# A combining stage, two norms, a projection and a turning stage of a graph layer in one stage of five groups of tiles

### What does this kernel compute?

```python
    # _L0_ffn_ref
    topk_vals, topk_idx = jax.lax.top_k(gate_logits, TOP_K)
    topk_w = jax.nn.softmax(topk_vals, axis=-1)
    ...
    out = jnp.einsum('ted,te->td', y, combine)
    ...
    # _L1_gnn_ref
    xn = _layernorm(x, ln1_g, ln1_b)
    ...
            q = (xn @ Wq + bq).reshape(n, H, DH)
            k = (xn @ Wk + bk).reshape(n, H, DH)
            v = (xn @ Wv + bv).reshape(n, H, DH)
    ...
    x = x + _L0_ffn_ref(_layernorm(x, axis=-1)[None], ...)[0]
    xn = _layernorm(x, axis=-1)
    x = x + _L1_gnn_ref(xn, edge_attr_64, edge_weight, edge_index, ...) + _L1_mix_ref(xn[None], ...)[0]
```

### What does the change do?

`stage_combine`, the norms "n2" and "n5", `stage_project` and "n2t" are replaced by one stage, `stage_merge`. It walks over five groups of five tiles. VectorE combines, norms and norms again a group, and between these steps adds the biases to the projections of the group before it. TensorE turns a group's `xn` (kept in `sh.xt` by ScalarE), turns its second norm tile by tile, and projects each tile from a small buffer `cols` that ScalarE fills with gain and shift applied. SyncE stores k and v of a tile as before, and spills `sh.x` and `sh.xn` group by group, in ten transfers where there were two. Weights and biases are loaded at the start of the stage. `sh.q` and `sh.work` are allocated earlier, and the semaphores are cleared ahead of the stage. The gather on GpSimd is unchanged (16 buffers).

```diff
--- before
+++ after
-def stage_combine(nc, sh):
+def stage_merge(nc, sh, ln_gain, ln_shift, w, bq, bk, bv):
...
+        rows = sb("rows", [P, B, D])
...
+        cols = sb("cols", [P, 2, KB, P])
+        kv = sb("kv", [P, 4, KV])
+        turned = ps("turned", [P, 2, 512])
+        again = ps("again", [P, 2, 512])
+        out = ps("out", [P, 2, 2, 512])
...
+            @block.sync
+            def _(sp):
+                sp.dma_start(w_s[:, :, :], w).then_inc(loaded, 16)
+                sp.dma_start(affine[:, 0, :], ln_gain).then_inc(loaded, 16)
+                sp.dma_start(affine[:, 1, :], ln_shift).then_inc(loaded, 16)
+                for n, v in enumerate((bq, bk, bv)):
+                    sp.dma_start(b_s[:, n * D:(n + 1) * D], v.partition_broadcast(P)).then_inc(loaded, 16)
+
+                def send(t):
+                    sp.wait_ge(kept, t + 1)
+                    sp.dma_start(sh.kv_d[t * P:(t + 1) * P, :], kv[:, t % 4, :]).then_inc(stored[t % 4], 16)
+
+                for g in range(TG + 1):
+                    a = slice(g * TU, (g + 1) * TU)
+                    if g >= 1:
+                        send((g - 1) * TU)
+                    if g < TG:
+                        sp.wait_ge(x_ready, g + 1)
+                        sp.dma_start(sh.x_d[:, a, :], sh.x[:, a, :]).then_inc(sh.spilled, 16)
+                    if g >= 1:
+                        send((g - 1) * TU + 1)
+                        send((g - 1) * TU + 2)
+                    if g < TG:
+                        sp.wait_ge(rows_ready[0], TU * (g + 1))
+                        sp.dma_start(sh.xn2_d[:, a, :], sh.xn[:, a, :]).then_inc(sh.spilled, 16)
+                    if g >= 1:
+                        send((g - 1) * TU + 3)
+                        send((g - 1) * TU + 4)
+                for q in range(4):
+                    sp.wait_ge(stored[q], 16 * len(range(q, NT, 4)))
...
+            @block.tensor
+            def _(pe):
+                def turn(t):
+                    pe.wait_ge(rows_ready[0], t + 1)
+                    if t >= 2:
+                        pe.wait_ge(turn_kept, t - 1)
+                    for k in range(KB):
+                        last = pe.transpose(turned[:, t % 2, k * P:(k + 1) * P], sh.xn[:, t, k * P:(k + 1) * P],
+                                            sh.ident[:, :])
+                    last.then_inc(turn_ready, 1)
+
+                def turn_again(t):
+                    pe.wait_ge(rows_ready[1], t + 1)
+                    if t >= 2:
+                        pe.wait_ge(again_kept, t - 1)
+                    for k in range(KB):
+                        last = pe.transpose(again[:, t % 2, k * P:(k + 1) * P], sh.work[:, t, k * P:(k + 1) * P],
+                                            sh.ident[:, :])
+                    last.then_inc(again_ready, 1)
+
+                def project(t):
+                    pe.wait_ge(again_kept, t + 1)
+                    if t >= 2:
+                        pe.wait_ge(kept, t - 1)
+                    for a, z in ((0, 2 * D), (2 * D, 3 * D)):
+                        for k in range(KB):
+                            last = pe.matmul(out[:, t % 2, a // (2 * D), 0:z - a], cols[:, t % 2, k, :],
+                                             w_s[:, k, a:z], start=(k == 0), stop=(k == KB - 1))
+                    last.then_inc(prod, 1)
+
+                pe.wait_ge(loaded, 96)
+                for g in range(TG):
+                    for t in range(g * TU, (g + 1) * TU):
+                        turn(t)
+                    turn_again(g * TU)
+                    for t in range(g * TU, (g + 1) * TU):
+                        if t + 1 < (g + 1) * TU:
+                            turn_again(t + 1)
+                        project(t)
+
+            @block.scalar
+            def _(act):
+                act.wait_ge(loaded, 96)
+                for g in range(TG):
+                    a = slice(g * TU, (g + 1) * TU)
+                    for n in range(2):
+                        act.wait_ge(var_ready[n], g + 1)
+                        act.activation(std[:, n, a], var[:, n, a], ACT.Sqrt).then_inc(std_ready[n], 1)
+                    for t in range(g * TU, (g + 1) * TU):
+                        act.wait_ge(turn_ready, t + 1)
+                        act.activation(sh.xt[:, :, t * P:(t + 1) * P],
+                                       turned[:, t % 2, 0:D].rearrange("p (k n) -> p k n", k=KB), ACT.Copy).then_inc(turn_kept, 1)
+                    for t in range(g * TU, (g + 1) * TU):
+                        act.wait_ge(again_ready, t + 1)
+                        if t >= 2:
+                            act.wait_ge(prod, t - 1)
+                        for k in range(KB):
+                            last = act.activation(cols[:, t % 2, k, :], again[:, t % 2, k * P:(k + 1) * P], ACT.Identity,
+                                                  bias=affine[:, 1, k:k + 1], scale=affine[:, 0, k:k + 1])
+                        last.then_inc(again_kept, 1)
+
             @block.vector
             def _(dve):
-                for n in range(2 * NT):
-                    t, j = n // 2, n % 2
-                    dve.wait_ge(gathered[n % B], past[n % B] + 16 * (n // B + 1))
-                    if j == 1:
-                        dve.drain()
-                    dve.scalar_tensor_tensor(out=sh.x[:, t, :], in0=rows[:, n % B, :], scalar=sh.pair[:, t, j:j + 1],
-                                             in1=sh.x[:, t, :], op0=ALU.mult, op1=ALU.add).then_inc(used, 1)
+                def combine(t):
+                    for j in range(2):
+                        n = 2 * t + j
+                        dve.wait_ge(gathered[n % B], past[n % B] + 16 * (n // B + 1))
+                        if j == 1:
+                            dve.drain()
+                        last = dve.scalar_tensor_tensor(out=sh.x[:, t, :], in0=rows[:, n % B, :],
+                                                        scalar=sh.pair[:, t, j:j + 1], in1=sh.x[:, t, :],
+                                                        op0=ALU.mult, op1=ALU.add).then_inc(used, 1)
+
+                def biases(t):
+                    dve.wait_ge(prod, t + 1)
+                    if t >= 4:
+                        dve.wait_ge(stored[t % 4], 16 * (t // 4))
+                    dve.tensor_tensor(sh.q[:, t, :], out[:, t % 2, 0, 0:D], b_s[:, 0:D], ALU.add)
+                    dve.tensor_tensor(kv[:, t % 4, 0:D], out[:, t % 2, 0, D:2 * D], b_s[:, D:2 * D], ALU.add)
+                    dve.tensor_tensor(values[:, t % 4, :, 0:DH], out[:, t % 2, 1, 0:D].rearrange("p (h d) -> p h d", h=H),
+                                      b_s[:, 2 * D:3 * D].rearrange("p (h d) -> p h d", h=H), ALU.add).then_inc(kept, 1)
+
+                def measure(n, of, g):
+                    tiles = range(g * TU, (g + 1) * TU)
+                    for t in tiles:
+                        dve.bn_stats(stats[:, n, t, :], of[:, t, :])
+                    dve.drain()
+                    for t in tiles:
+                        dve.bn_aggr(mean_var[:, n, t, :], stats[:, n, t, :])
+                    dve.drain()
+                    a = slice(g * TU, (g + 1) * TU)
+                    dve.tensor_scalar(var[:, n, a], mean_var[:, n, a, 1], EPS, None, ALU.add).then_inc(var_ready[n], 1)
+
+                def norm(n, to, of, g):
+                    a = slice(g * TU, (g + 1) * TU)
+                    dve.wait_ge(std_ready[n], g + 1)
+                    dve.reciprocal(rstd[:, n, a], std[:, n, a])
+                    dve.drain()
+                    for t in range(g * TU, (g + 1) * TU):
+                        dve.tensor_scalar(to[:, t, :], of[:, t, :], mean_var[:, n, t, 0:1], rstd[:, n, t:t + 1],
+                                          ALU.subtract, ALU.mult).then_inc(rows_ready[n], 1)
+
+                for q in range(4):
+                    dve.memset(values[:, q, :, DH:VW], 1.0)
+                dve.wait_ge(loaded, 96)
+                for g in range(TG):
+                    t, b = g * TU, (g - 1) * TU
+                    for u in range(3):
+                        combine(t + u)
+                    if g >= 1:
+                        biases(b)
+                    for u in range(3, TU):
+                        combine(t + u)
+                    dve.drain().then_inc(x_ready, 1)
+                    if g >= 1:
+                        biases(b + 1)
+                    measure(0, sh.x, g)
+                    if g >= 1:
+                        biases(b + 2)
+                    norm(0, sh.xn, sh.x, g)
+                    dve.drain()
+                    measure(1, sh.xn, g)
+                    if g >= 1:
+                        biases(b + 3)
+                    norm(1, sh.work, sh.xn, g)
+                    if g >= 1:
+                        biases(b + 4)
+                for t in range((TG - 1) * TU, NT):
+                    biases(t)
...
-                    sp.wait_ge(spilled, 16 * (2 + KB * TG))
```

(59 more changed lines are left out.)

### What does the profiler show before the change?

The page is one execution under the profiler, slowest core; times in us unless marked ns, Lnnn a source line. Parts: engine busy times, 40 slices in busy tenths (PEclk is TensorE's granted clock), DMA queues, the critical chain, the costliest instruction groups (busy, mean ns, idle before and its releaser), DMA issues. The chain is left out here.

```text
span 4173.5 us, 62571 instructions
## 1 busy us (share of the span) xinstructions
PE 3092.1 (74%) x13267; PEld 2399.9 (58%) x13268; DVE 2297.8 (55%) x5155; ACT 1688.2 (40%) x3836; POOL 1947.1 (47%) x1857
## 2 busy tenths in 40 slices
PE   2587777777777389418645999999999998369594
PEld 1466666666654168415424777777777776246362
DVE  5244343333445100243567999999999997821414
ACT  1333333333341023111214777777777775132221
POOL 2477777777730410310107676666666664300101
PEclk9777777777877589759867999999999999679797
DMA  5455555555510156422016777777777775100000
GB/s 156 153 144 142 144 146 143 142 142 145 146 48 1 57 185 211 138 94 76 0 36 202 213 219 216 212 216 219 216 216 215 214 220 155 39 20 0 21 0 33
DMA packets 347042, 552.78 MB, mean 132 GB/s; under 512 B 169815, under 2 KB 230755, under 8 KB 343093
## 3 DMA queue, kind: packets, MB, share of 16 engines
q0 software_dynamic: 114432, 353.45, 29.8%
q1 hardware_dynamic: 232289, 197.83, 16.5%
q10 hardware_dynamic: 260, 0.80, 0.1%
HBM read 489.26 MB, written 63.83 MB: 133 GB/s over the span
## 5 line engine op out<-in xcount | busy, mean ns | idle before, releaser
L2239 POOL DMA_INDIRECT store<-kv_d,flash_index x832 | 893.2, 1074 | 401.1 <-issue 227.3
L814 POOL DMA_INDIRECT agg_rows<-xn_d,agg_index x832 | 792.0, 952 | 321.0 <-issue 224.5
L839 ACT ACTIVATE agg_rows<-agg_rows,weight_of 128x256 f32<-128x256 f32 x832 | 368.4, 499 | 607.6 <-DMA agg_rows<-xn_d,agg_index 605.8
L989 PE MATMUL agg_sums<-agg_rows,agg_member 128*128 128x257 f32 x1664 | 512.0, 475 | 134.3 <-DVE agg_member L918 129.9
L989 PEld LDWEIGHTS agg_sums<-agg_rows,agg_member 128*128 128x128 f32 x1664 | 396.7, 244 | 231.3 <-issue 99.8
L925 DVE TENSOR_TENSOR acc<-acc,agg_sums 128x257 f32 x416 | 176.5, 424 | 587.8 <-PE agg_sums L989 500.5
L2264 PE MATMUL flash_query<-q,flash_mem_t 128*128 x1664 | 410.8, 390 | 50.3 <-DVE store L2472 40.0
L2277 PE MATMUL flash_sums<-store,flash_member 128*128 128x264 f32 x1664 | 424.1, 388 | 2.2 <-DVE store L2537 2.2
L2264 PEld LDWEIGHTS flash_query<-q,flash_mem_t 128*128 128x128 f32 x1664 | 311.9, 192 | 103.1 <-issue 62.5
L981 PE MATMUL agg_edge<-agg_we,agg_feats 65*128 65x32 f32 x1664 | 274.7, 335 | 112.2 <-DMA agg_feats<-in_ef_t_dram 112.2
L2277 PEld LDWEIGHTS flash_sums<-store,flash_member 128*128 128x128 f32 x1664 | 314.3, 191 | 60.0 <-issue 2.4
(11 more groups left out here) (409 smaller groups left out, 4756.4 us busy)
## 6 DMA issues: line engine op xcount, KB each, us to landing
expert_w<-in_L_ffn_W_dram SPq DMA_DIRECT2D x64, 512.0 KB, 4.5
agg_feats<-in_ef_t_dram SPq DMA_DIRECT2D x52, 512.0 KB, 6.9
flash_goal<-goal_d SPq DMA_DIRECT2D x52, 512.0 KB, 4.2
agg_rows<-xn_d,agg_index POOLq DMA_INDIRECT x832, 2.8
ep_d<-agg_ep SPq DMA_DIRECT2D x52, 256.0 KB, 3.1
store<-kv_d,flash_index POOLq DMA_INDIRECT x832, 4.3
flash_ep<-ep_d SPq DMA_DIRECT2D x416, 32.0 KB
flash_flags<-flags_d SPq DMA_DIRECT2D x416, 32.0 KB
```

The lines of the kernel that those rows point to most:

```text
L814: pool.indirect_dma_start(rows[:, q, 0:D], None, sh.xn_d, bass.IndirectOffsetOnAxis(ap=index[:, q:q + 1], axis=0)).then_inc(gathered[u], 16)
L839: act.activation(rows[:, q, 0:D], rows[:, q, 0:D], ACT.Copy, scale=sh.weight_of[:, bass.ds((UI * i + u) * SUBS + k, 1)]).then_inc(weighted, 1)
L989: last = pe.matmul(sums[:, u % 4, 0:W], member[:, u % WI * SUBS + k, :], rows[:, q, :], start=(k == 0), stop=(k == SUBS - 1))
L2239: pool.indirect_dma_start(ring[:, s, :], None, sh.kv_d, bass.IndirectOffsetOnAxis(ap=index[:, s:s + 1], axis=0)).then_inc(gathered[p][g], 16)
```

### What were the times without the change?

| | |
|---|---|
| time, median of 3 runs | 4178.6 us (4175.66 to 4182.76) |
| the profiled execution's own time | 4175.13 us |
| its span | 4173.5 us |
| busy in the span: TensorE matmul, VectorE, ScalarE, GpSimd | 74%, 55%, 40%, 47% |
| mean granted TensorE clock | 0.847 of full speed |

### What was expected?

VectorE was taken to bound the merged stage: 27 first group + 100 four groups + 18 tail + 6 edges + 6 low clock = 157 us against 224, saving 67 us, so 4111 us, from 4088 to 4143 us in 8 cases of 10.

### Did it help?

New time over old: 0.9759, so faster.

The changed kernel takes 4077.86 us (median of 4 runs, 4076.82 to 4080.39) where the kernel before takes 4178.52 us: 0.9759 of it, with a 95% interval of 0.9742 to 0.9776. That is 100.7 us less. The profiled execution took 4076.82 us, with a span of 4075.1 us.

A forecast was written before the change was run, and what follows sets the result against it.

The forecast's parts named there:

- VectorE is the longer, TensorE some 17 us a group: Merged stage, per group: VectorE about 24 us, against TensorE's 13 us of projection and some 4 us of turning.
- The first group 27 us: Start of the merged stage: ten gathers end about 16 us in, and two norms add 11 us.
- Drains and waits in ten short norms: about 24 us a group, four more groups 100 us: Merged stage: VectorE's 89.5 us busy plus drains and waits gives about 24 us a group; four more groups make 100.
- The last group's projections stand alone, 18 us; edges, last stores and first loads 6 us: End of the merged stage: 5 x 2.6 us and 5 us of latency, 18 us; edges, stores and loads add 6 us.
- TensorE's clock will sometimes be low, 6 us: Merged stage: 6 us added for low clock, read from VectorE's waits of 5.4 and 1.6 us for first projected tiles.
- The spills hide: Merged stage: the spills of x and xn were to add no time of their own.
- the clock at 0.5 throughout: Merged stage: a group takes some 32 us and the tail 30 us, 191 us in all, saving only 33 us.
- a group's steps waiting for each other so that nothing overlaps: Merged stage at the low clock: 273 us, ending at about 4227 us; any slower kernel had a chance of 0.03.

### Why the saving was larger than predicted

The main cause of the outcome is the overlap: the combining gathers, the projection on TensorE and the spills now run under VectorE's instructions, which set the length of the four groups behind the first. The five stages of before, 224.4 us long, became one of 128.2 us, which is 96.2 of the 98.4 us between the two profiled spans. With the projections of a group no longer interleaved with the next group the stage was 178.0 us long, with all gathers ahead of the norms 170.8 us. Moving just the spills, in the kernel before, saved 17.8 us. These effects, 49.8, 42.6 and 17.8 us, are no shares of the gain and add up to more than it, as each was measured alone.

The forecast had this mechanism and got its size wrong: it said 4111 us, from 4088 to 4143 us, and 4077.86 us were measured, 33 us less. Of these, 28.8 us are in the stage, forecast at 157 us; the rest is outside it.

Point by point:

- "VectorE is the longer, TensorE some 17 us a group" held: VectorE sets the pace of a group. 17.3 us of VectorE instructions added to the stage made it 18.5 us longer; half of the projection's matmuls left out made it 9.8 us shorter, 6.4 of them in the tail, where VectorE only waits for TensorE. TensorE is busy for 16.1 to 19.1 us a group, so it is a close second. By an estimate, five tiles at the 5.49 us that one took at a granted clock of 0.50 are 27 us, and at that clock TensorE would set the pace.
- "The first group 27 us" held: 27.1 us. The loads that hold the first combine back to 8.4 us after the stage's start seem to cost little, because the gathers run on meanwhile and the combining of the last of the group's ten begins at 15.1 us; no run left these loads out.
- **"Drains and waits in ten short norms: about 24 us a group, four more groups 100 us" is the step that failed, by its size.** They took 22.0, 19.5, 20.9 and 19.0 us, 81.4 us together, 18.6 us less than the term, and 23.5 us less without the waits at the low clock, for which the forecast had a term of its own. VectorE is busy for 17.8 to 17.9 us of a group and, beside two waits for a projected tile, loses 1.2 to 1.6 us to drains and small steps; the forecast had put 6 to 8 us there without a row to read it from. The stages before already told of a smaller overhead: a norm of 22 us had 19.04 us of VectorE busy, with both of the stage's edges in the rest. The waits for the square root are gone as well, as a tile's bias additions fill them, but that is little: with the additions moved behind both norms such a wait was 0.27 us, 0.5 us a group.
- "The last group's projections stand alone, 18 us; edges, last stores and first loads 6 us" was too large by 4.3 us. The loads lie inside the first group's 27.1 us, and the tail with its last store and its edge took 19.7 us, for 18 + 6 = 24 us.
- "TensorE's clock will sometimes be low, 6 us" came out nearly so, for waits inside the groups: VectorE waited 3.01 and 1.91 us, 4.9 us in all, for first tiles at a clock of 0.63 and 0.55. They are part of the 81.4 us; without them the groups took 76.5 us. The reading behind this term was only in part right: of the waits of 5.4 and 1.6 us for the first two tiles of the kernel before, the second is no sign of a low clock, as VectorE waits 1.71 us for a tile at the full one.
- Together: 27 + 100 + 18 + 6 + 6 = 157 us forecast, 27.1 + 81.4 + 19.7 = 128.2 us measured. Of the 28.8 us between them, 23.5 are drains and small steps of the groups, 4.3 the tail with the edges and 1.1 the clock.
- "The spills hide" held: VectorE's way to the last tile was as long with the ten transfers beside it (124.6 us) as without them (124.5 us), and two whole ones at the end made the stage 6.7 us longer.
- The two worse cases did not come. One had the clock at 0.5 throughout and saved only 33 us; the granted clock was 0.89 to 0.96 in the groups. The other, a group's steps waiting for each other so that nothing overlaps, gave 4227 us; even without the interleaving of projections the kernel took 4134.0 us.

The Trainium skill, on the page "VectorE: DVE Perf Modes", section "The DRAIN you can't avoid", says that the next VectorE instruction does not start until the pipe of the one before it is empty, and adds that one that is not held starts earlier. Here the three bias additions of a tile, 0.41 to 0.42 us each, start 0.33 to 0.35 us apart, so each starts some 0.08 us before the one ahead of it has ended by the profile. The same section says that a semaphore after each of a chain of VectorE copies costs nothing extra, and this trace agrees: five norming instructions with an increment each take 1.71 us together, five statistics without one 1.72 us.

Outside the merged stage the changed kernel gained another 2.2 us between the two profiled executions, which no experiment explains and which is less than the spread of one kernel's runs (4175.7 to 4182.8 us before).

### What carries over to other kernels?

Where stages in a row each fill another engine, cut the work into groups and let the busiest engine run through without a pause; then its own busy time, read from the rows of before, plus the filling of the first group and the emptying of the last, is the forecast, and an allowance for overheads should come from a row as well: here 1.2 to 1.6 us a group, not 6. Let the work of the group before fill the waits for other engines: it took 49.8 us off this stage, nearly all of it waits for projected tiles. Read a small change by the length of its stage in the trace, since here the rest of the kernel moved by as much as 9 us by itself.

### What did the runs show of the hardware?

- TensorE's granted clock fell from 1.00 to 0.50, from 2.4 to 1.2 GHz, inside a stage in whose groups TensorE was busy for 84 to 88% of the time. After idle stretches of 1.93 and 1.72 us ahead of the turning, with shorter ones behind them, the first projected tile took 5.07 and 5.49 us; in the groups where that stretch was 1.42 and 1.49 us it took 2.85 us. The length of that stretch alone does not tell: with all tiles combined first, one of 1.22 us was followed by a tile of 4.29 us at a clock of 0.65. With the first group's first tile, which took 4.47 us after a start in which TensorE was mostly idle, three tiles cost TensorE 1.6 to 2.6 us more each. The Trainium skill, "TensorE: Matmul & The Clock Gate", Part 1, gives 1.2 GHz for the idle state and 2.4 GHz for the busy one; the trace agrees, as the tiles at a granted clock of 0.50 and 1.00 differ by a factor of 1.9 (5.49 and 2.85 us).
- Transfers of all kinds at up to 204 GB/s did not slow VectorE: a combining instruction took 483 ns on average where it took 484 ns before, and a gather occupied GpSimd for 969 ns where it took 948 ns.
- The same two spills of 3.2 MB needed 16.5 us from issue to landing of the second when they stood at the end of the merged stage, with stores of k and v beside them, and 19.8 us in the kernel before, with loads of weights and biases beside them.
- Identical instructions after the merged stage took up to 10 us longer in one build than in another (from the next stage's first load to the end 2226.9 us with doubled statistics, 2216.8 us in the changed kernel). No run tells why.
